# Projection work cut in thirds of a term, the weighing shifted by one score, and statistics loads queued ahead of a store

**Profile.** How to read it: one execution, slowest core, us unless ns; L and a number is a source line. 1 busy time by engine, 2 the same in 40 slices (tenths; PEclk the granted TensorE clock), 3 DMA queues, 4 the chain that set the end, 5 groups by cost and what they waited for, 6 DMA issues and landing times. The chain is left out here.

```text
span 3052.5 us, 151591 instructions
## 1 busy us (share of the span) xinstructions
PE 2947.1 (97%) x70175; PEld 2346.8 (77%) x70175; DVE 2010.6 (66%) x2665; ACT 1945.1 (64%) x3156; POOL 2746.9 (90%) x2043
## 2 busy tenths in 40 slices
PE   6999999999999999999999999999999999999999
PEld 4677777878777777887877777787787878878766
DVE  7666666666666666666666666666666666666663
ACT  4566676766565567676666566767666666666555
POOL 2788999999888899999989799999999989999998
PEclk9999999999999999999999999999999999999999
DMA  3110110110111101010001101101000000000000
GB/s 133 32 39 28 31 37 23 38 32 16 33 36 38 31 26 43 16 54 16 23 26 44 46 16 30 39 28 42 20 19 23 16 23 16 23 17 22 17 21 18
DMA packets 93082, 94.15 MB, mean 31 GB/s; under 512 B 44320, under 2 KB 90400, under 8 KB 92448
## 3 DMA queue, kind: packets, MB, share of 16 engines
q1 hardware_dynamic: 92448, 84.44, 9.2%
HBM read 56.10 MB, written 18.87 MB: 25 GB/s over the span
## 5 line engine op out<-in xcount | busy, mean ns | idle before, releaser
L986 POOL TENSOR_TENSOR PLO<-PE 128x768 f16<-128x768 f32 x1727 | 2507.5, 1466 | 244.2 <-ACT PE L635 227.1
L795 DVE TENSOR_REDUCE mx<-MX 128x2 f32<-128x768 f32 x1728 | 1655.6, 958 | 913.0 <-PE MX L445 891.6
L635 ACT ACTIVATE PE<-SL 128x768 f32<-128x768 f32 x1728 | 1400.5, 810 | 986.3 <-PE SL L471 986.3
L510 PE MATMUL OB<-V,PE 64*128 64x129 f16 x20736 | 1450.5, 219 | 11.5 <-POOL PLO L986 10.2
L507 PE MATMUL OB<-V,PLO 64*128 64x65 f16 x20736 | 1356.6, 191 | 0.0
L510 PEld LDWEIGHTS OB<-V,PE 64*128 64x128 bf16 x20736 | 1108.2, 94 | 172.4 <-POOL PLO L986 21.8
L471 PE MATMUL SL<-QK 64*128 64x384 f16 x10368 | 1159.3, 324 | 11.6 <-ACT PE L635 9.4
L507 PEld LDWEIGHTS OB<-V,PLO 64*128 64x128 f16 x20736 | 1013.2, 95 | 139.0 <-issue 1.8
L381 PE MATMUL PJ<-X,WT 64*128 64x384 f16 x6624 | 978.8, 323 | 5.7 <-issue 5.7
L445 PE MATMUL MX<-QK 64*128 64x384 f16 x3456 | 592.6, 325 | 42.1 <-DVE mx L795 40.9
L471 PEld LDWEIGHTS SL<-QK 64*128 64x128 f16 x10368 | 469.2, 94 | 160.1 <-ACT PE L635 19.8
(11 more groups left out here) (109 smaller groups left out, 1013.9 us busy)
## 6 DMA issues: line engine op xcount, KB each, us to landing
gx<-x SPq DMA_DIRECT2D x36, 768.0 KB, 4.9
xr<-x SPq DMA_DIRECT2D x96, 192.0 KB, 2.5
out<-xr SPq DMA_DIRECT2D x96, 192.0 KB, 1.9
X<-x SPq DMA_DIRECT2D x6, 768.0 KB, 8.5
CR<-c SPq DMA_TRANSPOSE x96, 2.4
QK<-wk SPq DMA_DIRECT2D x1, 1024.0 KB, 9.1
QK<-wv SPq DMA_DIRECT2D x1, 1024.0 KB, 11.3
QK<-wq SPq DMA_DIRECT2D x1, 1024.0 KB, 12.0
```

Source lines behind the costliest of these rows:

```text
L510: last = pe.matmul(acc, upper, v, start=begin, stop=False, skip_group_check=True)
L635: act.activation(PE32[:, s % PB, :].rearrange("p (h n) -> p h n", h=2), SL[:, :, 0:CH], ACT.Exp, scale=1.0 / SS).then_inc(s_exp, 1)
L795: nc.vector.tensor_reduce(mx3[:, n % 2, :, k], MX[:, :, 0:CH], AX.X, ALU.max).then_inc(s_mxf, 1)
L986: nc.gpsimd.tensor_tensor(PLO[:, s % PB, :], PE32[:, s % PB, :], PE32[:, s % PB, :].bitcast(BF16)[:, 1:4 * CH:2], ALU.subtract).then_inc(s ...
```

**Old kernel.**

- time, median of 3 runs (lowest, highest): 3061.51 us (3053.64, 3065.14)
- profiled execution, its time: 3054.18 us
- its span: 3052.5 us
- mean granted TensorE clock: 0.995

**Reference program.**

```python
def reference(x, Wq, Wk, Wv, Wsc, gamma):            # x: 4 x 512 x 48 x 48, float32
    x0, x = x, _gn(x)                                # 32 groups, eps 1e-5
    b, c, w, h = x.shape
    n = w * h                                        # 2304 positions, 8 heads of 64
    q = einsum('bchw,oc->bohw', x, Wq).reshape(b, 8, 64, n)
    k = einsum('bchw,oc->bohw', x, Wk).reshape(b, 8, 64, n)
    v = einsum('bchw,oc->bohw', x, Wv).reshape(b, 8, 64, n)
    attn = softmax(einsum('bhdn,bhdm->bhnm', q, k), axis=-1)
    out = einsum('bhnm,bhdm->bnhd', attn, v)
    out = out.reshape(b, w, h, 512).transpose(0, 3, 1, 2)
    sc = einsum('bchw,oc->bohw', x, Wsc)
    return x0 + gamma * out + sc
```

**Patch.** The projection terms are dealt out in thirds (a third is 128 of a term's 384 columns) by the list THIRDS, where SLOTS dealt whole terms. A term that is cut between two steps is issued as two matmuls with two weight loads, except for the value projection, which is in pieces of 128 columns anyhow. In most steps the second half of the weighing of a tile now stands behind the next step's scores, and the first half of the following tile behind the projection. SyncE's queue issues the load of the next piece of the statistics before the store of the chunk before, where it was issued after that store, at the start of the next turn of the loop. The wait for the first keys of an image's projection names the one piece that it reads. VectorE's reciprocal of a chunk comes after its copies out of PJ.

```diff
--- before.py
+++ after.py
@@ -57,15 +57,15 @@
 
 
 STARTS = (0, 4, 8, 13)
-SLOTS = (3, 3, 3, 3, 3, 3, 3, 3, 3, 2, 3, 2, 2, 3, 2, 3, 2, 2)
+THIRDS = (9, 9, 5, 13, 9, 9, 9, 9, 8, 8, 8, 5, 7, 8, 8, 8, 5, 7)
 TERMS = 3 * CT
 
 
 def block_of(k):
 
     b = max(i for i, at in enumerate(STARTS) if at <= k)
-    lo = sum(SLOTS[STARTS[b]:k])
-    return b, lo, lo + SLOTS[k]
+    lo = sum(THIRDS[STARTS[b]:k])
+    return b, lo, lo + THIRDS[k]
 
 
 def unit_in(J):
@@ -283,6 +283,16 @@
                 sp.wait_ge(s_pjd, LEFT["sc", n])
                 sp.dma_start(out[rows, cols], xr[:, n % 3, :]).then_inc(s_st[n % 3], 16)
 
+            def stats_piece(n):
+                g, c = divmod(n, NCH)
+                b, j = divmod(g, PAIRS)
+                if j == 0 and b + 1 < BATCH:
+                    if c:
+                        sp.wait_ge(s_gst, NCH * (b + 1) + c)
+                    elif b:
+                        sp.wait_ge(s_gno, NCH * b)
+                    load_piece(b + 1, c)
+
             def shift_rows(n):
 
                 sp.wait_ge(s_cc, 2 * n + 2)
@@ -298,15 +308,9 @@
                 src = (wk, wq, wv, wsc)[w].rearrange("(t p) c -> p t c", p=P)
                 sp.dma_start(wnat[:, w, :, :], src).then_inc(s_wld[w], 16)
             load_x(0)
+            stats_piece(0)
             for n in range(CHUNKS):
-                g, c = divmod(n, NCH)
-                b, j = divmod(g, PAIRS)
-                if j == 0 and b + 1 < BATCH:
-                    if c:
-                        sp.wait_ge(s_gst, NCH * (b + 1) + c)
-                    elif b:
-                        sp.wait_ge(s_gno, NCH * b)
-                    load_piece(b + 1, c)
+                b = n // NCH // PAIRS
                 if norm_piece(n) is not None:
                     if norm_piece(n):
                         sp.wait_ge(s_gno, NCH * b + norm_piece(n))
@@ -319,6 +323,7 @@
                     shift_rows(0)
                 if n + 1 < CHUNKS:
                     shift_rows(n + 1)
+                stats_piece(n + 1)
                 if n:
                     store(n - 1)
             sp.wait_ge(s_fo, 1)
@@ -366,7 +371,7 @@
                 if hi == 6:
                     last.then_inc(s_pj, 1)
 
-            def term(u, rows, i, a):
+            def term(u, rows, i, a, end):
 
                 kind, dst = u[0], bank(u)
                 g, c = divmod(u[1], NCH) if kind == "sc" else u[1:]
@@ -378,29 +383,30 @@
                     m = c * QT + a
                     return pe.matmul(dst[:, a * P:(a + 1) * P], X[rows, b % 2, p, t, m * P:(m + 1) * P],
                                      WT[rows, 2, wp, t, j * P:(j + 1) * P], **edge)
-                return pe.matmul(dst[:, 0:CH], WT[rows, WEIGHT[kind], wp, t, j * P:(j + 1) * P],
-                                 X[rows, b % 2, p, t, c * CH:(c + 1) * CH], **edge)
-
-            def slot(J, i):
+                return pe.matmul(dst[:, a * P:end * P], WT[rows, WEIGHT[kind], wp, t, j * P:(j + 1) * P],
+                                 X[rows, b % 2, p, t, c * CH + a * P:c * CH + end * P], **edge)
+
+            def thirds(J, lo, hi):
 
                 begun, ended = unit_in(J), unit_in(J - 1)
-                if begun and i == 0:
+                if begun and lo == 0:
                     left(same_bank_before(begun))
                     if begun[0] == "k" and begun[1] % PAIRS == 0:
-                        pe.wait_ge(s_gno, NCH * (begun[1] // PAIRS))
-                if ended and i == 0:
+                        pe.wait_ge(s_gno, NCH * (begun[1] // PAIRS - 1) + begun[2] + 1)
+                if ended and lo == 0:
                     pe.wait_ge(s_low, PLACE[ended] - OPENING + 1)
-                low = (QT if begun[0] == "v" else 1) if begun else 0
-                high = (QT if ended[0] == "v" else 1) if ended else 0
-                for a in range(QT):
-                    if a < low:
-                        one = term(begun, slice(0, D), i, a)
-                        if i == TERMS - 1 and a == low - 1:
-                            one.then_inc(s_low, 1)
-                    if a < high:
-                        one = term(ended, slice(D, P), i, a)
-                        if i == TERMS - 1 and a == high - 1:
-                            one.then_inc(s_pj, 1)
+                for i in range(lo // 3, (hi + 2) // 3):
+                    first, end = max(lo - 3 * i, 0), min(hi - 3 * i, 3)
+                    for a in range(first, end):
+                        last = i == TERMS - 1 and end == 3
+                        if begun and (a == first or begun[0] == "v"):
+                            one = term(begun, slice(0, D), i, a, end)
+                            if last and (begun[0] != "v" or a == 2):
+                                one.then_inc(s_low, 1)
+                        if ended and (a == first or ended[0] == "v"):
+                            one = term(ended, slice(D, P), i, a, end)
+                            if last and (ended[0] != "v" or a == 2):
+                                one.then_inc(s_pj, 1)
 
             def result(n, rows):
 
@@ -554,41 +560,34 @@
                     b, lo, hi = block_of(k)
                     score(n, k)
                     if k == LAG:
+                        thirds(4 * n + b, lo, lo + 7)
                         if U < TOPS:
                             top(U)
-                        slot(4 * n + b, lo)
-                        slot(4 * n + b, lo + 1)
+                        thirds(4 * n + b, lo + 7, hi)
                         weigh(s - LAG, 0)
-                        slot(4 * n + b, lo + 2)
-                        weigh(s - LAG, 1)
                         continue
-                    if lo == 0:
-                        if s >= LAG:
-                            weigh(s - LAG, 0)
-                        if U < TOPS:
-                            top(U)
-                        if s >= LAG:
-                            weigh(s - LAG + 1, 0)
-                    elif k - 1 in STARTS:
-                        if s > LAG:
-                            weigh(s - LAG - 1, 1)
-                        if U < TOPS:
-                            top(U)
-                    else:
-                        if s >= LAG:
-                            weigh(s - LAG, 0)
-                        if U < TOPS:
-                            top(U)
+                    if s > LAG:
+                        weigh(s - LAG - 1, 1)
+                    if k == LAG - 1 and n:
+                        weigh(s - LAG, 0)
+                    if U < TOPS:
+                        top(U)
+                    if lo == 0 and s > LAG:
+                        weigh(s - LAG, 0)
                     if n and k in (11, 16):
                         result(n - 1, slice(0, D) if k == 11 else slice(D, P))
-                    for i in range(lo, hi):
-                        if k == 2 and i == lo + 1 and s >= LAG:
+                    if k == LAG - 1:
+                        thirds(4 * n + b, lo, lo + 3)
+                        if n:
                             weigh(s - LAG, 1)
-                        slot(4 * n + b, i)
-                    if s > LAG and k != 2 and lo:
-                        weigh(s - LAG, 1)
+                        thirds(4 * n + b, lo + 3, hi)
+                        continue
+                    thirds(4 * n + b, lo, hi)
+                    if lo and s > LAG:
+                        weigh(s - LAG, 0)
                     if root_unit(n, k):
                         root(*root_unit(n, k)[1:], U + 1)
+            weigh(STEPS - LAG - 1, 1)
             for s in range(STEPS - LAG, STEPS):
                 weigh(s, 0)
                 weigh(s, 1)
@@ -928,12 +927,12 @@
                         evacuate_lower(n - 1)
                     if U < TOPS:
                         top(U)
-                    if k == LAG and n:
-                        invert(n - 1)
                     if k == 4 and n and root_unit(n - 1, MT - 1) and root_unit(n - 1, MT - 1)[2] == 1:
                         root_invert(root_unit(n - 1, MT - 1)[1])
                     if done_at(s):
                         leave(done_at(s))
+                    if k == LAG and n:
+                        invert(n - 1)
                     if stats_part(n, k):
                         b, p, t = stats_part(n, k)
                         if t == 0:
```

**Effect.** The edit saved 3.6% of the run time.

The kernel takes 2947.78 us, the median of 4 runs (2946.36 to 2948.76), against 3059.49 us for the kernel before in the same comparison: a ratio of 0.9635, 95% interval 0.9615 to 0.9655. So 112 us went, where about 37 were forecast. The profiled span is 2945.1 us, 107.4 us shorter than before, at a granted TensorE clock of 0.997.

What follows compares the result with a forecast made beforehand. TensorE was taken to set the pace, busy 2947.1 of 3052.5 us, with only about 105 us idle to gain. The sum was 3061.5 - 34 - 6 + 3, about 3024 us, 80% range 3008 to 3042.

Steps and rivals of the forecast that it cites:

- where the long waits come from: Before a chunk's first statistics: VectorE waits 42.7 us, 16 times, for the gx load queued behind a store.
- minus 34 us for the load: Running maximum's matmuls: with the gx load ahead of the store, nearly all 35.5 us of waits for VectorE go.
- minus 6 us for GpSimd's slack: Blocks' starts: later weighing halves give GpSimd more slack, saving 6 of 10.2 us of waits for its lower parts.
- even slots count as zero: Projection terms: even slots keep steps from running at different lengths, counted at zero.
- plus 3 us for the cuts: Terms split inside: seven cuts per chunk, estimated 5 ns each, over 96 chunks add 3 us.
- the prediction's other side: All 1728 steps: cuts and later weighing cost TensorE some 40 ns each, plus 69 us, about 3090 us; slower 0.04.

**Why the gain was foreseen and three times too small.**

The main cause of the measured outcome is that the change took away several hold-ups of TensorE, and the prediction priced only one of them at more than 6 us. Each was undone by itself in the new kernel (2947.8 us). With the statistics load behind the store it took 2986.1, with the old order of the weighing 2989.3, with whole terms in the last two blocks of a chunk 2969.1, and with the running maximum's matmuls first in the fourth step 2964.1: 38, 42, 21 and 16 us more. The four don't add up to the 112 us of the change, though their sum of 118 comes near: the old order of the weighing and the early maximum both lengthen the same fourth step, so part of it is counted twice. The largest part that also stands alone is the load: with it moved and nothing else, the old kernel took 3010.4 instead of 3059.2 us. VectorE's reciprocal, which also moved, wasn't tried by itself.

**Right: where the long waits come from.** The prediction traced VectorE's 42.7 us of waiting for the statistics' data to a load queued behind a store, and said that moving it takes the waits away. They are gone, and with the load back behind the store they return: 43.0 us, 16 times.

**Mis-sized: minus 34 us for the load.** By the medians it measured 49 us alone and 38 in the full change, by the profiled spans 42.5 and 40.8. The prediction took the 35.5 us of matmul waits for the price. The steps hit grew by more: the fourth and fifth step of such a chunk had 6.08 us on average, where other chunks had 3.47, which makes 47 us over 18 chunks. With the load moved alone, these 18 chunks did give 47 us back, and some 5 us were lost again where three chunks wait for the next image's data. What the growth beyond the matmul waits consists of isn't shown.

**Mis-sized: minus 6 us for GpSimd's slack.** The prediction took the 10.2 us of matmul waits for GpSimd as the ceiling. With the old order of the weighing put back, the first steps of a chunk and of its last block alone take some 27 us more. The old order asks for the lower part of a tile one step earlier at the start of each block, and the weight loads then wait 33.5 us for GpSimd, against 1.2 us in the new kernel.

**Failed: even slots count as zero.** The prediction said that dealing the projection terms out evenly keeps steps from running at different lengths, and counted that at zero. The step from "the same work in both" to "the same time" is wrong, since a step has a floor that isn't TensorE's. The scores have a single buffer, SL: the scores of a tile can't start before the exponential of the tile before has read it. That loop is 0.81 us of exponential and 0.76 us until the next scores are there, 1.57 us. A step with 6 thirds of a term needs 1.51 us of TensorE and takes 1.57, one with 9 takes 1.67, so short steps don't give back all that long ones cost. Whole terms in the last two blocks cost 21 us. The floor was shown twice: in the last of the 16 blocks, steps without any projection took 1.57 us too, and with a third of each exponential left out, so that it took 0.60 us, they took 1.36 and the steps of 6 thirds 1.51, while those of 9 stayed at 1.67.

**Missed: the fourth step of a chunk.** It took 1.80 us before and 1.64 after, and no term of the sum stood for it. There VectorE empties OB, which collects the result, before it reads the running maximum, and the step also held both halves of a weighing, the first of which waits for that emptying. Putting the maximum's matmuls first costs 16 us, and the old order of the weighing brings the 1.80 back even with these matmuls late, 11 us together with the third step. So both moves are needed.

**Missed: the wait for the first keys of an image.** The old kernel waited, at the first projection terms of each of three images, until GpSimd had normalised all six pieces of that image: 5.7 us in the matmuls' list, 3 times. The new one waits for the piece that it reads, and the wait is gone. The first steps of these three chunks took 4.30 us before and 1.67 after; in the new kernel with the old order of the weighing they took 2.3. So about 2 us of each belong to this wait, some 6 us in all. It wasn't undone by itself.

**Mis-sized: plus 3 us for the cuts.** The prediction put a cut at 5 ns; no run shows that term. No price can be seen: a step of 8 thirds with a cut takes 1.61 us, one of 9 without takes 1.67, and a third of a 0.16 us term is 0.05. Nor did the 69 us appear that the prediction's other side feared from cuts and a later weighing.

**Why the sum could not see it.** The prediction took the idle time of the matmuls, 105 us, as all there was to gain. It fell by 52.5 us, and the time in which the matmuls counted as busy fell by 54.9. In the old kernel the waits for the running maximum were 16 in the matmuls' list, 35.5 us, but 97 in the weight loads', 58.0 us. Running the maximum's matmuls first in the new kernel cost 16 us, and the matmuls' waits for VectorE stayed at 0.7 us; only the weight loads' waits rose, from 3.1 to 40.7 us. A likely reason, argued from the records: a matmul of 384 columns is on record for 0.32 us, but the next may start 0.16 us after it (three projection matmuls of the old kernel start at 2355.55, 2355.71 and 2355.87 us, 0.32 us each). A wait of that length is covered by the matmul still on its way, and counts as busy.

The Trainium skill's page "Perfetto Trace Analysis", section "Identifying the Most-Contended Engine", says that the matmul busy share is no good measure of how close TensorE is to its limit, and to look at the weight loads' share (beside the rate of arithmetic). The trace agrees: the matmul share is 97% before, 98% after and 98% with the short exponential, while the weight loads' goes 77%, 83% and 92%. It is a pointer and no measure: the new kernel and the one with the maximum first have 71226 weight loads each, busy for 2433.8 and 2357.0 us. The same page of the Trainium skill, section "Optimization Strategy", says that a gap that keeps coming back on the engine that should be full can mean too little room for the next tile. The 1.57 us floor, with its single SL, is of that kind; a second SL wasn't tried.

**What to carry to other kernels.**

Before a rearrangement of "the same work" is counted as zero, measure the length of a step by the distance of some instruction that comes once in it, sort the steps by their load, and look for a length that lighter steps don't go below. Such a floor can be a loop through another engine and a single buffer, as here; shortening the other engine's part in a trial shows whether it is. Work should be dealt out so that no step lies under it while another lies over. When TensorE is at 97%, as here, read the waits of the weight loads beside those of the matmuls. A load that is needed soon should not stand in a queue behind a store that waits for a late result.

**What had not been expected.**

- Taking away a wait that the list of matmul idle time didn't show brought 16 us in 95 steps (0.17 us each); the weight loads' list had it.
- A step shorter than GpSimd's part is possible for some steps: 1.36 us with 1.47 us of work for GpSimd, which has five buffers to fall behind in. A later step of 1.82 us makes up for it.
- Cutting a 384-column matmul into two, with one more weight load, cost nothing visible: 8 thirds took 1.61 us and 9 took 1.67.
